# Linear attention and masked cross-attention of layer 0 in one block of a four-layer decoder kernel on eight cores

### Which function is being tuned?

```python
x = x + _L0_attn_ref(_layernorm(x), Wq, Wk, Wv, Wo, norm_w)
x = x + _L0_xattn_ref(_layernorm(x), ctx, ctx, mask, Wq, bq, Wk, bk, Wv, bv, Wo, bo)
x = x + _L0_ffn_ref(_layernorm(x), weight, bias)

def _L0_attn_ref(...):            # 8 heads of 16
    o = causal linear attention: sum over earlier rows of (q.k) v
    denom = maximum(abs(sum(q * cumsum(k))), 1)
    o = rmsnorm(o / denom, norm_w)
    return einsum('bse,de->bsd', o, Wo)

def _L0_xattn_ref(query, key, value, mask, ...):   # one head of 128
    scores = (query @ Wq + bq) (key @ Wk + bk)^T / sqrt(128)
    scores = where(mask == 0, -1e9, scores)
    return softmax(scores) @ (value @ Wv + bv) @ Wo + bo

def _L0_ffn_ref(x, weight, bias):  # one scale for the whole of x, one for the weight
    return einsum('bsd,od->bso', fake_quant_fp8(x), fake_quant_fp8(weight)) + bias
```

### What was edited?

The two blocks become one. Context, key map and values are computed by turns that follow the last batch of the linear attention, between the turns of its last duo; the layer norm scales of the first 12 tiles are computed there too, those of the last 4 behind the last residual. In the cross-attention each of h, hT, s, p, pT and the PSUM banks of hT, scores, pT and y has two buffers. The key bias of a duo is added by one matmul of 256 columns, ahead of the four score matmuls, instead of four of 64; probabilities are turned by transposes instead of matmuls with the identity; normalising moves from VectorE to ScalarE, the bias bo from rows of x (GpSimd) into the values (VectorE). The quantisation of the feed-forward weight moves to VectorE's start. The loads of the weights of L0_attn and L0_ffn are issued behind the first quarter of x instead of behind all of it.

The removed `l0_cross`, and the turns that only gained a second buffer, are left out.

```diff
+def in_turns(eng, steps):
+
+    first = -max(lead for lead, _, _ in steps)
+    last = max(turns - lead for lead, _, turns in steps)
+    for turn in range(first, last):
+        for lead, step, turns in steps:
+            if 0 <= turn + lead < turns:
+                step(turn + lead)
+
+
+def linear_attention_and_cross(nc, net):
 
     H, D, G = 8, 16, 2
     J = H // G
     DUO, FIRST = 2, 4
...
-    w = net.weights["L0_attn"]
+    w, wx, w8 = net.weights["L0_attn"], net.weights["L0_xattn"], net.weights["L0_ffn"]["W"]
+    CROSS, TT, PREPARE = ALL // DUO, DUO * T, ALL
+    EARLY = DUO * T * (CROSS - 1)
+    x_scale = P ** -0.5
...
+                    if b == 0:
+                        pe.wait_ge(amax_ready, 1)
+                        pe.transpose(amax_ps, amax[:].to_broadcast([P, P]), ident).then_inc(amax_psum, 1)
+                        pe.wait_ge(net.loaded["L0_attn"], 16)
...
-                in_turn(pe, [(0, state_turn), (0, diagonal_turn), (1, input_turn), (-1, rows_turn), (1, project_turn),
-                             (-2, columns_turn), (0, output_turn), (-2, final_turn)], ALL)
+                def context_turn(_):
+                    pe.wait_ge(net.loaded["ctx"], 16)
+                    pe.wait_ge(net.loaded["L0_xattn"], 16)
+                    pe.wait_ge(s_ready, T * ALL)
+                    for n in range(ALL * C // P):
+                        last = pe.transpose(ctx_ps[:, n * P:(n + 1) * P], net.ctx[:, n, :], ident)
+                    last.then_inc(ctx_psum, 1)
+                    pe.wait_ge(ctx_ready, 1)
+                    pe.matmul(x_k_ps, wx["Wk"], net.ctxT[:], start=True, stop=True).then_inc(x_kv_psum, 1)
+                    pe.matmul(x_v_ps, wx["Wv"], net.ctxT[:], start=True, stop=True).then_inc(x_kv_psum, 1)
+
+                def map_turn(_):
+                    pe.wait_ge(x_k_ready, 1)
+                    pe.matmul(map_ps, wx["WqT"], x_kT[:], start=True, stop=True).then_inc(map_psum, 1)
+                    pe.matmul(bias_ps, wx["bq"], x_kT[:], start=True, stop=True).then_inc(map_psum, 1)
+
+                def values_turn(_):
+                    pe.wait_ge(x_v_ready, 1)
+                    for b in range(ALL):
+                        last = pe.matmul(values_ps[:, b // 4, (b % 4) * P:(b % 4 + 1) * P], x_vT[:, b * C:(b + 1) * C], wx["Wo"], start=True, stop=True)
...
+                def x_score_turn(c):
+                    pe.wait_ge(x_hT_ready, c + 1)
+                    if c == 0:
+                        pe.wait_ge(ones_ready, 1)
+                        pe.wait_ge(map_ready, 2)
+                    if c > 1:
+                        pe.wait_ge(x_s_step, 2 * (c - 1))
+                    pe.matmul(x_s_ps(c), ones[:], key_bias[:, DUO * c:DUO * (c + 1)].rearrange("o b t c -> o (b t c)"), start=True, stop=False)
+                    for t in range(TT):
+                        own = slice((DUO * c + t // T) * C, (DUO * c + t // T + 1) * C)
+                        last = pe.matmul(x_s_ps(c)[:, t * C:(t + 1) * C], x_hT[:, c % 2, t * P:(t + 1) * P], key_map[:, own], start=False, stop=(t == TT - 1))
+                    last.then_inc(x_s_psum, 1)
+
+                def x_probs_turn(c):
+                    pe.wait_ge(x_p_ready, TT * (c + 1))
+                    if c == 0:
+                        pe.wait_ge(values_ready, 1)
+                    if c > 1:
+                        pe.wait_ge(x_pT_ready, c - 1)
+                    for t in range(TT):
+                        last = pe.transpose(x_pT_ps(c)[:, t * P:(t + 1) * P], x_p[:, c % 2, t, :], ident)
+                    last.then_inc(x_pT_psum, 1)
+
...
+                in_turns(pe, [(-PREPARE - 2, x_score_turn, CROSS), (-PREPARE - 3, x_probs_turn, CROSS),
+                              (0, state_turn, ALL), (0, diagonal_turn, ALL), (1, input_turn, ALL), (-1, rows_turn, ALL),
+                              (-PREPARE, context_turn, 1), (1, project_turn, ALL), (-PREPARE - 1, map_turn, 1), (-PREPARE - 1, x_input_turn, CROSS),
+                              (-2, columns_turn, ALL), (-PREPARE - 1, values_turn, 1), (0, output_turn, ALL), (-2, final_turn, ALL),
+                              (-PREPARE - 3, x_output_turn, CROSS)])
...
+                def map_turn(_):
+                    act.wait_ge(map_psum, 1)
+                    act.mul(key_map[:], map_ps, x_scale).then_inc(map_ready, 1)
+                    act.wait_ge(map_psum, 2)
+                    act.mul(key_bias[:], bias_ps.rearrange("o (b c) -> o b c", c=C).unsqueeze(2).to_broadcast([1, ALL, T, C]), x_scale).then_inc(map_ready, 1)
...
+                def x_normal_turn(c):
+                    act.wait_ge(x_centred, 1 if TT * (c + 1) <= EARLY else 2)
+                    if c > 1:
+                        act.wait_ge(x_hT_psum, c - 1)
+                    for t in range(TT):
+                        n = c * TT + t
+                        act.activation(x_h[:, c % 2, t, :], net.x[:, n, :], ACT.Identity, bias=x_nmr[:, n:n + 1],
+                                       scale=net.rstd[:, n:n + 1]).then_inc(x_h_ready, 1)
...
+                in_turns(act, [(-PREPARE - 3, x_probs_turn, CROSS),
+                               (1, input_turn, ALL), (-1, rows_turn, ALL), (-PREPARE, context_turn, 1), (1, project_turn, ALL),
+                               (-PREPARE - 1, map_turn, 1), (-PREPARE - 1, x_input_turn, CROSS),
+                               (-2, columns_turn, ALL), (0, output_turn, ALL), (2, lambda b: normal_turn(b) if b > 1 else None, ALL),
+                               (-PREPARE - 2, x_score_turn, CROSS), (-PREPARE, x_normal_turn, CROSS)])
...
+                    if n + 1 == 2 * FIRST:
+                        dve.wait_ge(net.loaded["L0_ffn"], 16)
+                        dve.tensor_reduce(amax[:], w8, X, ALU.max, apply_absolute_value=True).then_inc(amax_ready, 1)
                 dve.wait_ge(moments, ALL_TILES)
                 norm_scales(dve, net, norm_step, slice(FIRST, ALL_TILES), norm_steps(FIRST))
                 centre(slice(FIRST, ALL_TILES))
+                quantising = Steps(dve, quant_step, 0, SCALE_STEPS + 1 + QUANT_STEPS)
+                dve.wait_ge(amax_psum, 1)
+                fp8_scale(quantising, amax_ps, amax_all[:], w_scale[:], net.w_inverse[:])
+                quantising.done(dve.tensor_scalar(w_scaled[:], w8, w_scale[:], None, ALU.mult))
+                quantising.settle()
+                quantise(quantising, w_scaled[:], w_power[:], net.w_quantised[:])
+                quantising.close()
                 dve.wait_ge(net.loaded["L0_attn"], 16)
...
-                in_turn(dve, [(0, state_turn), (0, diagonal_turn), (-1, rows_turn), (-2, final_turn)], ALL)
+                def x_scales(some, before):
+                    norm_scales(dve, net, x_norm_step, some, before)
+                    dve.wait_ge(x_norm_step, before + norm_steps(some.stop - some.start))
+                    dve.scalar_tensor_tensor(x_nmr[:, some], net.mean[:, some], -1.0, net.rstd[:, some], ALU.mult, ALU.mult).then_inc(x_centred, 1)
+
+                def early_scales_turn(_):
+                    dve.wait_ge(h_ready, T * ALL)
+                    dve.wait_ge(tail_step, tail_steps * (CROSS - 1))
+                    x_scales(slice(0, EARLY), 0)
+
+                def mask_turn(_):
+                    dve.wait_ge(net.loaded["mask"], 16)
+                    dve.tensor_scalar(keep[:], net.mask[:], 0, None, ALU.not_equal).then_inc(mask_ready, 1)
+                    dve.wait_ge(mask_ready, 1)
+                    dve.tensor_scalar(penalty[:], keep[:], -1.0, 1.0e9, ALU.add, ALU.mult).then_inc(mask_ready, 1)
+
+                def late_scales_turn(_):
+                    dve.wait_ge(tail_step, tail_steps * CROSS)
+                    x_scales(slice(EARLY, ALL_TILES), norm_steps(EARLY))
+
+                def values_turn(_):
+                    dve.wait_ge(values_psum, 1)
+                    dve.tensor_tensor(values[:], values_ps.rearrange("c a (b d) -> c (a b) d", d=P),
+                                      wx["bo"][0:C].unsqueeze(1).to_broadcast([C, ALL, P]), ALU.add).then_inc(values_ready, 1)
+
...
+                in_turns(dve, [(-PREPARE - 2, x_score_turn, CROSS), (-PREPARE - 3, x_final_turn, CROSS), (-PREPARE - 4, x_ends_turn, CROSS),
+                               (0, state_turn, ALL), (0, diagonal_turn, ALL), (-PREPARE, early_scales_turn, 1), (-1, rows_turn, ALL),
+                               (-PREPARE, mask_turn, 1), (-PREPARE - 1, values_turn, 1), (-2, final_turn, ALL), (-PREPARE - 1, late_scales_turn, 1)])
...
-    "L0_attn": linear_attention, "L0_xattn": l0_cross, "L0_ffn": quantised_linear,
+    "L0_attn": linear_attention_and_cross, "L0_ffn": quantised_linear,
...
-        load("L0_attn")
+            if part == 0:
+                load("L0_attn")
+                load("L0_ffn")
```

(144 more changed lines are left out.)

182 lines of the change are left out of this document (removed).

### What did one profiled run look like?

How to read it: one execution, slowest core, us unless ns; L and a number is a source line. 1 busy time by engine, 2 the same in 40 slices (tenths; PEclk the granted TensorE clock), 3 DMA queues, 4 the chain that set the end, 5 groups by cost and what they waited for, 6 DMA issues and landing times. The chain is left out here.

```text
span 515.3 us, 6350 instructions; the slowest of 8 cores (497.7 to 515.3 us)
## 1 busy us (share of the span) xinstructions
PE 361.8 (70%) x2190; PEld 249.5 (48%) x2190; DVE 217.2 (42%) x717; ACT 127.4 (25%) x272; POOL 92.4 (18%) x110
## 2 busy tenths in 40 slices
PE   0899947899316488836477573887977857674797
PEld 0677733687203455623133332666864335243485
DVE  4466655444774751035845423531225443305000
ACT  2365512313000102210014202330211521032441
POOL 1511121100032100000010300008422000300292
PEclk9999985755556799965859768697997887675889
DMA  7910000000000000059300000059109100000200
GB/s 204 307 64 2 3 0 3 0 0 1 0 1 0 0 1 0 1 127 325 121 0 1 1 1 0 0 98 206 28 3 285 41 2 0 1 0 1 83 0 10
DMA packets 11504, 24.76 MB, mean 48 GB/s; under 512 B 968, under 2 KB 8400, under 8 KB 10320
## 3 DMA queue, kind: packets, MB, share of 16 engines
q1 hardware_dynamic: 11472, 24.36, 17.3%
HBM read 24.15 MB, written 0.20 MB: 47 GB/s over the span
## 5 line engine op out<-in xcount | busy, mean ns | idle before, releaser
L1542 PE MATMUL psum<-L_ffn_hT,experts_L_ffn 128*128 128x256 f32 x192 | 52.5, 421 | 2.3 <-DVE L_ffn_hidden L1616 2.0
L1542 PEld LDWEIGHTS psum<-L_ffn_hT,experts_L_ffn 128*128 128x128 f32 x192 | 40.2, 213 | 10.6 <-issue 3.8
L1530 PE MATMUL psum<-L_ffn_hidden,experts_L_ffn 128*128 128x256 f32 x128 | 32.9, 397 | 7.7 <-POOL L_ffn_hidden L1488 5.0
L1530 PEld LDWEIGHTS psum<-L_ffn_hidden,experts_L_ffn 128*128 128x128 f32 x128 | 25.3, 200 | 12.2 <-POOL L_ffn_hidden L1488 5.4
L130 DVE TENSOR_TENSOR x<-x,psum 128x256 f32<-128x256 f32 (+1 forms) x9 | 4.9, 539 | 61.2 <-PE psum L1565 42.0
L1488 POOL TENSOR_TENSOR L_ffn_hidden<-L_ffn_hidden,L_ffn_spread 128x512 f32<-128x512 f32 x16 | 20.0, 1267 | 37.8 <-DMA L_ffn_spread<-scratch 27.7
L1616 DVE TENSOR_TENSOR L_ffn_hidden<-L_ffn_gate,psum 128x512 f32<-128x512 f32 x17 | 11.7, 687 | 35.5 <-ACT L_ffn_gate L1578 35.4
L1494 POOL TENSOR_TENSOR L_ffn_hidden<-L_ffn_hidden,L_ffn_spread 128x512 f32<-128x512 f32 x16 | 19.7, 1265 | 16.1 <-DMA L_ffn_spread<-scratch 14.9
L390 DVE TENSOR_TENSOR l0a_sT<-psum,w_consts 128x1024 f32<-128x1024 f32 x16 | 18.8, 1218 | 4.2 <-PE psum L238 4.2
L1578 ACT ACTIVATE L_ffn_gate<-psum 128x512 f32<-128x512 f32 x17 | 10.2, 597 | 40.9 <-PE psum L1542 40.9
L1583 ACT ACTIVATE L_ffn_hidden<-psum,w_L_ffn 128x256 f32<-128x256 f32 x32 | 13.4, 471 | 15.9 <-PE psum L1542 15.8
(11 more groups left out here) (492 smaller groups left out, 780.1 us busy)
## 6 DMA issues: line engine op xcount, KB each, us to landing
experts_L_ffn<-in_L_ffn_experts SPq DMA_DIRECT2D x4, 1536.0 KB, 18.8
L_ffn_spread<-scratch SPq DMA_DIRECT2D x8, 512.0 KB, 13.0
experts_L_ffn<-in_L_ffn_experts SPq DMA_DIRECT2D x4, 1024.0 KB, 11.3
x<-in_x SPq DMA_DIRECT2D x4, 256.0 KB, 6.4
experts_L_ffn<-in_L_ffn_experts SPq DMA_DIRECT2D x4, 256.0 KB, 6.3
L_ffn_spread<-scratch SPq DMA_DIRECT2D x1, 1024.0 KB, 5.9
w_L_attn<-in_L_attn SPq DMA_DIRECT2D x1, 896.0 KB, 9.0
w_L_xattn<-in_L_xattn SPq DMA_DIRECT2D x1, 833.0 KB, 16.3
```

What stands on the lines that cost most here:

```text
L1530: last = pe.matmul(y_ps, piece(n, j, parts - 1), hidden[:, n % RING, j, :], start=not started, stop=(n == steps - 1 and j == PAIR - 1))
L1542: last = pe.matmul(up_ps(n, i)[:, j * S:(j + 1) * S], piece(n, j, i), hT[:], start=True, stop=True)
```

### What were the times without the change?

| | before |
|---|---|
| median of 3 executions | 513.76 us (513.02 to 516.79) |
| profiled execution | 517.15 us; span of its slowest core (5) 515.3 us |
| spans of the eight cores | 497.7 to 515.3 us |
| mean granted TensorE clock by core | 0.783 to 0.815 of full speed |
| busy, core 5 | TensorE 361.8 us (70%), VectorE 217.2 (42%), ScalarE 127.4 (25%), GpSimd 92.4 (18%) |

### Did it help?

Change in run time: -4.2%.

The changed kernel takes 493.39 us (median of 4 executions, 491.23 to 494.29) against 514.39 us for the kernel before beside it: a ratio of 0.958, 95% interval 0.953 to 0.963. The spans of its eight cores are 480.2 to 489.9 us (497.7 to 515.3 before). Its profiled execution took 491.23 us; the profile is again of core 5. In some executions of any version the cores of one die run longer at a lower granted clock; the times of the experiments are medians of the executions without this, and the one profile taken in such an execution, that of the probabilities turned by matmuls, is read on its other die alone.

What follows compares the result with a forecast made beforehand. TensorE, 94% busy at half clock, was taken to bound the cross turns. Savings of 10 us in the drain and 6 us in the turns gave 513.8 - 16 = 498 us, 8 in 10 between 490 and 505.

Steps and rivals of the forecast that it cites:

- The gap: Drain before the cross-attention: preparation moves into the last norm chain's gap, first score at 84.5 instead of 94.6, 10 us saved.
- the early scales: Drain, VectorE: standing ahead of the last norm chain, they delay it by about 2.5 us.
- the values products: Drain, TensorE: they delay the last projection of the linear attention by about 1 us.
- The turns: Four cross-attention turns, bounded by TensorE: 9 us less work, of which 6 us saved.
- the key bias: Cross turns: a bias matmul pair costs about 0.6 us, four become one wider, 1.4 us a turn saved.
- held back 3 us: Cross turns: the full-clock stretch before and the last turn's VectorE and ScalarE chain keep some 3 of 9 us.
- The second buffers: Cross turns: no gain is listed for them; TensorE, 94% busy at half clock, bounds the turn.
- The transposes: Cross turns: probabilities turned by transposes take about 1.1 us instead of 1.97, 0.9 us a turn saved.
- The start: Startup: TensorE starts about 3 us sooner, but x lands about 1.5 us later and quantisation intervenes; no gain expected.
- The quantisation: Startup: the weight quantisation, some 2.5 us, stands before VectorE's first turn.
- The forecast's other side: Filled gap costs TensorE its full clock: 21 us of matmul work falls to half, ending at 519 us; slower 0.02.

### Why was the prediction right, and where its sum was off?

The kernel went from 514.4 to 493.4 us, 21 us; forecast were 16 us, to 498, and the range of 490 to 505 held it. The main cause is twofold, and both halves lie before the feed-forward part, which starts 20.8 us earlier (137.2 to 116.4, medians of the cores). The first score of the cross-attention starts 10.7 us earlier, because its preparation runs while the last norm chain of the linear attention leaves TensorE idle. And the stretch from the first score to the feed-forward part shrinks from 43.15 to 32.95 us, because TensorE, which was 94% busy at half clock in the late turns, has 3.1 us less to do in each. Undoing the hidden preparation alone cost 8.4 us, undoing the single wide key bias alone 5.4; for the rest the account below is in part argued.

**The gap (forecast 10 us, measured 10.7).** Right in mechanism. With the preparation put back behind the attention, and all else as changed, the first score came at 92.5 us instead of 83.4 and the kernel took 501.5 us; counted from the last masked product, filling the gap is worth 8.4 us. The rest comes with the joined block: before, the last residual and the first score were 13.8 us apart, with the preparation behind it in one block they were 10.6 us apart. These 3.1 us, less the 0.8 lost by the last masked product, make up the 10.7. TensorE's wait of 1.15 us for the scale of the feed-forward weight is one part of them; the removed boundary and the rest were not separated.

That the size fits so well is partly luck. The forecast let the early scales delay the norm chain by 2.5 us and the values products the last projection by 1; measured on core 5 are 2.0 and 1.1. But the last residual ends up only 1.8 us further behind the last masked product (17.0 us instead of 15.3), since the last projection and the transposes ahead of it now run at the full clock: the projection takes 1.16 us instead of 2.05. This gain and the late start were both left out of the forecast, and about cancel.

**The turns (forecast 6 us, measured 10.2).** Here the sum was off. The forecast took 1.4 us a turn for the key bias and 0.9 for the transposes, 2.3 in all, and held back 3 us for the parts that would not shorten. The turn went from 9.88 to 6.75 us, by 3.13, and four times that less 10.2 shows that 2.3 us were held back: over the whole stretch TensorE was 85 to 87% busy before and 71 to 73% after (by core), so its ends do wait for other engines. The mis-sized term is the bias: its four matmuls were priced by their own 0.6 us each, but they also slowed the score matmuls that they stood between. In alternation each of the eight took 0.62 us; as changed, the four score matmuls in a row take 1.76 us and the bias ahead of them 1.15. A duo's scores fell from 4.93 to 2.91 us, by 2.0, which is 0.6 of the 0.8 us a turn that the forecast lacked. With the four bias matmuls put back alone they took 4.93 us again, the stretch grew by 5.4 us, and the kernel took 496.4 us.

**The second buffers (forecast: nothing).** Right. TensorE was 94% busy in the late turns before and 95% after, so there was little left for a second buffer to hide. With every wait tightened to one buffer the stretch grew by 0.8 us, to 33.7, and the kernel took 494.5 us.

**The transposes (forecast 0.9 us a turn).** Right as a price at a fixed clock: a duo's probabilities take 0.85 us instead of 1.90. As a gain it is doubtful. With the probabilities turned by matmuls again the kernel took 494.8 us, and with the normalised rows turned so too 492.6, neither told apart from 493.4. In the second of these the mean granted clock of the stretch was 0.67 to 0.83, against 0.54 to 0.58 as changed: what the transposes save in work came with a lower clock. Of the 10.2 us the run with four bias matmuls puts 5.4 on the bias and the run with one buffer 0.8 on the buffers. The 3.55 us that the transposes save where the clock stays near half would about fill the rest, but this share was not shown for the kernel before, whose probabilities were turned by matmuls near half clock on seven of its eight cores (0.51 to 0.53; on the eighth 0.60, and there the stretch took 38.7 us). Nor was the move of the normalising to ScalarE, or of the bias bo into the values, undone by itself.

**The start (forecast: no gain; measured a loss of 1.2 us).** The direction of the reasoning was right, that VectorE's chain takes back what the earlier weights give; its size was not. The quantisation was put at 2.5 us, its length before, but took 5.8 us (15.7 to 21.5), beside GpSimd's fills and its conversions of constants to bf16. With its last five steps moved into the gap the first masked product started at 18.6 us instead of 21.3 (20.1 before the change), the feed-forward part 2.5 us earlier, and the kernel took 491.0 us. What the order of the loads alone is worth wasn't tried.

**The forecast's other side**, that a filled gap might cost TensorE its full clock, did not come about: the gap ran at a granted clock of 1.00, where TensorE, standing still for some 5 us, had fallen to 0.50 before, and the layers behind took 370.3 us against 370.7.

### What carries over to other kernels?

Before pricing a new overlap, look at what the engine that bounds the stage does in the gaps of the stage ahead: work that waits for nothing there can be hidden, here worth 8.4 of the 10.6 us that passed between the last residual and the first score with the work behind the attention, while a second buffer under an engine that is already 94% busy was worth 0.8. Price a small matmul in the stream that it stands in, by start to start with its neighbours: four single-row bias matmuls between score matmuls cost 2.0 us a turn more than one wide one ahead of them, not the 1.4 that their own lengths gave. And before moving work into a free stretch of one engine, look at which engine works beside it there: the same five steps took 4.7 us beside GpSimd's fills and conversions and 1.5 us in the gap.

### What did the runs show of the hardware?

- Turning by matmul can be faster than by transpose, where the clock is higher with it. With both operands of the cross turns turned by matmuls TensorE had more to do, yet the stretch was 30.7 us on four cores (clock 0.83) and 35.8 to 36.0 us on four (0.67 or 0.68), against 32.95 on all with transposes (0.54 to 0.58). The Trainium skill, page "TensorE: Matmul & The Clock Gate", section "Part 4: PE-mode transpose", says that "HAM K=8/8 doesn't engage for transpose-mode"; K=8/8 is its name for the full clock. The trace agrees in part: the clock of these turns was lower with transposes, but transposes within other work did run at the full clock here (four in 0.66 us at a granted clock of 1.00, against 1.06 at 0.50). Whether the transposes or the less busy engine kept the clock down was not separated, and why the kernel before stayed near half clock on seven cores with its probabilities turned by matmuls stays open.
- TensorE can be busy without a gap and still at half clock: 7.00 of 7 us at 0.50, with both operands turned by matmuls (core 1).
- VectorE's steps from SBUF to SBUF beside GpSimd's work grew several times: a 128x128 step took 1.79 us beside a cast and 0.23 with GpSimd idle, another 1.22 beside a fill (MEMSET) and 0.28 with GpSimd idle in the kernel before. The masked product, which reads PSUM, did not grow: 2.36 us beside casts, with the last quantisation steps in the gap, and 2.34 with GpSimd idle. The Trainium skill, page "SBUF — State Buffer", section "SBUF: two separate sides", says that VectorE, in some modes or with two inputs from SBUF, and GpSimd share a pair of ports as an exclusive lock, which the instruction that starts first holds to its end. The trace agrees: the 1.79 us step, from 18.34 to 20.13, ends just as the cast that began at 18.09 does, at 20.06.
